# Stacked attentions: scores three batches ahead, row maxima split on GpSimd, the first two products with a subtraction of their own, stack copies begun sooner

## The chip, the cores and the metric

One Trainium2 chip, one core. The metric is device time in microseconds of one launch on that core; the time of a kernel is the median of several runs. The engines are TensorE (PE; PEld are its weight loads), VectorE (DVE), ScalarE (ACT), GpSimd (POOL) and SyncE (SP, which only issues DMAs here). SPq and ACTq are the DMA queues that SP and ACT issue to.

## The reference

A decoder of four layers, each of self-attention, cross-attention and a feed-forward part, on `x` (8, 128, 128) with a context of the same shape. Five of these parts are softmax attentions with 16 heads of 8 that go through one function of the kernel: the cross-attentions of all four layers and layer 3's self-attention.

```
L0, L1, L2 cross:  a = softmax(q k^T * scale)        # per batch and head, 128 x 128
L3 self:           a = softmax(where(mask, q k^T * scale, -inf))
L3 cross:          a = softmax(q k^T * scale - slope[head] * |i - j|)
out = (a v) @ Wo + bo ;  x = x + out                 # L2 works on exp(z - zmax) as v
```

q is a projection of the layer norm of x, k and v are projections of the context (of the layer norm of x in self-attention). The rest (latent attention, recurrence, three kinds of feed-forward) is not touched.

## The kernel before

The stages run one after the other: latent attention L0, cross L0, feed-forward L0, phase memory L1, cross L1, feed-forward L1, recurrence L2, cross L2, experts L2, self L3, cross L3, feed-forward L3. The five stacked attentions are calls of `stacked_attention` (L449 to L1032), which writes the order of each engine by hand, as a program for SP, PE, ACT, POOL and DVE, tied by semaphores. L0, L1 and L2 have neither mask nor bias; the code calls them `grouped`. Self L3 gets a mask, cross L3 a bias. Keys and values of the cross stages are made in earlier stages; self L3 makes its own.

**Stacks.** Queries and keys are split into three bf16 parts each (high, middle, low: a rounding, what is left, its rounding, what is left of that). Six of the nine products of parts are kept, and they are stacked along the contraction: 6 x 8 = 48 rows for a head. A stack has two tiles of 64 rows (`t`, 0 and 1; each holds 8 of the 16 heads) and the batches in two halves `h` of four. DMAs of 64 KB copy the parts into the stacks (L520, one `queue.dma_start` for a part, a term and a half), tile 0 issued by SP, tile 1 by ACT. The parts of the queries are made by ACT (L483 high, L770 middle) and DVE (L487 rest, L996 low). ACT's program makes the high and middle parts of both halves first and then issues its 12 copies (L768 to L781); SP issues each as soon as its part is there. In self L3 the keys are stacked too, for all eight batches at once, between the queries of half 0 and of half 1: 18 issues for each queue.

**A batch.** `scores(b, h)` (L612, PE) fills four PSUM banks with scores of half the heads, `largest` (L862, DVE) takes the row maxima, `split` (L874 to L880, DVE, four steps of 128x16) makes three bf16 parts of them, `turn_peaks` (L624, PE) transposes these, `take_peaks` (L736, ACT) copies them out of PSUM, and SP copies them by DMA (L551) into rows 48 to 50 of the query stack, under which the key stack has rows of minus one. `turned(b, h)` (L642, PE) then multiplies keys by queries again, with 51 rows, so that transposed scores less the maximum come out; `exponential` (L748, ACT) takes the exponential, `weigh` (L662, PE) multiplies with the values, `normalise_grouped` or `normalise` divides by the sums. With a mask, PE adds it to the scores by extra matmuls (L605) and DVE masks the exponentials (`keep_allowed`); with a bias DVE adds it (`bias_turned`, L888, and for the maxima PE).

**Orders.** PE: scores of batches 0 and 1, `turn_peaks(0)`, then for each batch b the loop of L703 to L719. Scores are two batches ahead there:

```
for b in range(B):
    turned(b, 0); turn_peaks(b + 1)
    scores(b + 2, 0); weigh(b - 1, 1)
    turned(b, 1); scores(b + 2, 1)
    weigh(b, 0)
```

DVE (L1007 to L1032): `largest` of both halves and `split` for batches 0 and 1; then, for each b, `largest(b + 2, 0)`, `largest(b + 2, 1)`, `split(b + 2)` and the normalisation of b - 1. ACT (L791 to L807): `take_peaks(0)`, then `exponential(b, 0)`, `take_peaks(b + 1)`, `exponential(b, 1)`. POOL, in the stage: the low part of the keys in self L3, the bias in cross L3, no step of the loops. In cross L0 more steps for a later stage (`prepare`) lie in the programs.

## Time and profile before

| | |
|---|---|
| median of 3 runs | 873.42 us (872.66 to 874.88) |
| profiled execution | 872.53 us, its span 870.6 us, mean granted TensorE clock 0.699 |
| PE busy | 551.5 us, 63% of the span (PEld 305.2 us, 35%) |
| DVE busy | 549.7 us, 63% |
| ACT busy | 342.1 us, 39% |
| POOL busy | 165.4 us, 19% |

The busy shares are means over stages of different kinds: what bounds a stage is read in that stage, from the waits, the timeline (one line for a run of like instructions: start, length, engine, line, operation, shapes, count, idle time before and what ended it) and the windows (busy time of each engine in a stretch). In the cross stages the loops run from the first exponential of batch 0 to the last of batch 7; the stretch ahead of them is the layer norm, the projection, the splitting and the copies.

### The profile page before, as it was taken

The numbers are of one execution on the slowest core, as the hardware profiler recorded it, in microseconds if no ns is written. First come the engines' busy times: TensorE is split into PE (matmuls) and PEld (weight loads), VectorE is DVE, ScalarE is ACT, GpSimd is POOL, SyncE is SP. The second block draws the span as 40 slices with busy tenths as digits, with TensorE's granted clock in tenths as the row PEclk, the third lists the DMA queues.
The fourth block names the chain that finished last, engine by engine and source line by source line (L and its number), as shares of the span: only waits on it lengthen the run. The fifth ranks groups of instructions, "written<-read, shape, count | busy, mean of one in ns | idle before, by whom it ended". The sixth has DMA issues, their size and how long they took to land. (4 is left out here: it accounts for less than half of the span.)

```text
span 870.6 us, 13152 instructions
## 1 busy us (share of the span) xinstructions
PE 551.5 (63%) x5101; PEld 305.2 (35%) x5110; DVE 549.7 (63%) x1173; ACT 342.1 (39%) x556; POOL 165.4 (19%) x121
## 2 busy tenths in 40 slices
PE   5999963773671437447545446489976587467654
PEld 2365541442321314323333224243343243323322
DVE  4798954776587458687000358557765587468667
ACT  3156643545465224354232324433322234223435
POOL 2894430000107100013000000005641200300010
PEclk9799975555695556756555557679987577758755
DMA  9300112000002020002000020000002211110000
GB/s 373 159 1 1 37 42 74 4 4 0 0 3 74 1 74 4 3 0 69 11 2 2 11 65 4 2 1 0 1 0 82 74 39 40 34 41 4 3 1 24
DMA packets 20156, 29.63 MB, mean 34 GB/s; under 512 B 3774, under 2 KB 15614, under 8 KB 19454
## 3 DMA queue, kind: packets, MB, share of 16 engines
q1 hardware_dynamic: 15342, 24.08, 8.1%
q10 hardware_dynamic: 4752, 4.72, 1.7%
q8 instruction: 40, 0.66, 0.3%
q14 instruction: 22, 0.18, 0.1%
HBM read 11.56 MB, written 0.52 MB: 14 GB/s over the span
## 5 line engine op out<-in xcount | busy, mean ns | idle before, releaser
L862 DVE TENSOR_REDUCE row_max<-psum 128x8 f32<-128x1024 f32 x80 | 96.4, 1218 | 58.4 <-PE psum L612 57.8
L748 ACT ACTIVATE probsT<-psum 128x1024 f32<-128x1024 f32 x64 | 65.6, 1024 | 81.3 <-PE psum L642 80.8
L338 POOL TENSOR_TENSOR residual<-residual,weights_L 128x1024 f32<-128x1024 f32 x7 | 15.0, 2147 | 270.5 <-DVE normed L309 186.2
L642 PE MATMUL psum<-scratch 51*128 51x128 bf16 x640 | 42.9, 275 | 33.7 <-DMA scratch<-peaksT 30.2
L612 PE MATMUL psum<-scratch 48*128 48x128 bf16 x640 | 43.8, 281 | 30.5 <-DMA scratch<-scratch 26.3
L2258 PE MATMUL psum<-normedT_padded,weights_L 128*128 128x512 f32 x128 | 62.3, 631 | 0.0
L2073 PE MATMUL psum<-scratch,weights_L 128*32 128x8 f32 x1016 | 37.5, 211 | 37.1 <-ACT scratch L2115 37.1
L327 PE MATMUL psum<-weights_C,normed 128*128 128x128 f32 x80 | 20.4, 421 | 47.3 <-DVE normed L309 47.3
L2041 DVE TENSOR_TENSOR residual<-residual,psum 128x1024 f32<-128x1024 f32 x1 | 1.2, 1220 | 76.1 <-PE psum L2086 76.1
L612 PEld LDWEIGHTS psum<-scratch 48*128 48x128 bf16 x640 | 27.2, 122 | 59.7 <-issue 52.0
L642 PEld LDWEIGHTS psum<-scratch 51*128 51x128 bf16 x640 | 24.5, 116 | 60.7 <-DMA scratch<-peaksT 42.1
L2115 ACT ACTIVATE scratch<-psum 128x8 f32<-128x8 f32 x128 | 22.8, 178 | 57.7 <-PE psum L2073 55.9
L662 PE MATMUL psum<-probsT,mean_values 128*18 128x128 f32 x768 | 44.7, 374 | 0.3
L2073 PEld LDWEIGHTS psum<-scratch,weights_L 128*32 128x32 f32 x1016 | 25.5, 140 | 52.6 <-ACT scratch L2115 49.6
L2238 POOL TENSOR_TENSOR scratch<-scratch 128x512 f32<-128x512 f32 x28 | 35.6, 1271 | 43.7 <-DVE scratch L2216 43.7
L1105 POOL TENSOR_TENSOR scratch<-scratch,weights_C 128x512 f32<-128x512 f32 x32 | 36.9, 1177 | 18.5 <-PE psum L1257 18.4
L2307 ACT ACTIVATE scratch<-psum,weights_L 128x512 f32<-128x512 f32 x32 | 22.0, 687 | 43.5 <-PE psum L2258 42.0
L1257 PE MATMUL psum<-scratch 128*128 128x512 f32 x64 | 33.6, 653 | 1.0 <-POOL scratch L1105 1.0
L2258 PEld LDWEIGHTS psum<-normedT_padded,weights_L 128*128 128x128 f32 x128 | 24.1, 198 | 27.9 <-issue 24.6
L2209 DVE SCALAR_TENSOR_TENSOR scratch<-psum,weights_L,scratch 128x512 f32<-128x512 f32 x32 | 24.0, 750 | 15.1 <-ACT scratch L2307 15.1
L327 PEld LDWEIGHTS psum<-weights_C,normed 128*128 128x128 f32 x80 | 13.9, 212 | 54.3 <-DVE normed L309 27.4
L662 PE MATMUL psum<-probsT,values 128*18 128x128 f32 x512 | 29.2, 367 | 3.7 <-DVE probsT L897 3.6
(360 smaller groups left out, 1227.2 us busy)
## 6 DMA issues: line engine op xcount, KB each, us to landing
scratch<-scratch SPq DMA_DIRECT2D x34, 128.0 KB
scratch<-scratch SPq DMA_DIRECT2D x60, 64.0 KB
scratch<-scratch ACTq DMA_DIRECT2D x60, 64.0 KB
weights_L<-in_L SPq DMA_DIRECT2D x1, 3160.0 KB, 19.1
weights_L<-in_L SPq DMA_DIRECT2D x1, 2561.0 KB, 24.7
weights_L<-in_L SPq DMA_DIRECT2D x1, 1958.0 KB, 13.1
weights_L<-in_L SPq DMA_DIRECT2D x1, 1476.0 KB, 6.9
scratch<-ternary_L SPq DMA_DIRECT2D x10, 128.0 KB
```

Of the source, the lines that this page charges most:

```text
L327: last = pe.transpose(by_batch(h)[:, i], normed[:, HB * h + i], ident)
L612: last = pe.matmul(by_batch(2 * h + t)[:, i], tile_of(query_stack, t, HB * h + i, b), tile_of(key_stack, t, HB * h + i, b), start=alone, s ...
L642: last = pe.matmul(by_batch(4 + t)[:, i], tile_of(key_stack, t, HB * h + i, b, stack_rows + PARTS), tile_of(query_stack, t, HB * h + i, b, ...
L662: last = pe.matmul(psum[LAT * i:LAT * i + 2 * (HD + 1), sums_bank(b), h * T:(h + 1) * T], values[:, b, 2 * i + h if grouped else HB * h + ...
L748: act.activation(flat(probsT[:, heads]), banks(4, 2) if bias is None else flat(biased_scores[:, heads]), ACT.Exp, scale=scale if bias is N ...
L862: vec.tensor_reduce(out, psum[:, 2 * h:2 * h + 2, :].rearrange("p t (i k) -> p t i k", k=T), AXIS_X, ALU.max).then_inc(half_max, 1)
L1105: last = pool.tensor_tensor(k_heads[:, 4 * g:4 * g + 4], k_rot[:, g, b:b + 1].broadcast_to([128, 4, T]), W("C", "latent_mask").unsqueeze(2 ...
L1257: last = pe.matmul(bank(quad), q_mapped[:, quad, b], k_heads[:, 4 * quad:4 * quad + 4], start=True, stop=True)
L2073: last = pe.matmul(banks(2, 2)[32 * j:32 * j + 32, t * B:(t + 1) * B], W("L2", "wh", 32 * j, 32), states[:, t - 1], start=False, stop=True ...
L2209: stt(out=gated[u % 3], in0=by_batch(pair), scalar=bias, in1=sig[u % 3], op0=ALU.add, op1=ALU.mult).then_inc(vec_done, V.step(f"g{u}"))
L2238: pool.tensor_tensor(total_at, total_at, part[u % 3], ALU.add).then_inc(pool_done, G.step(f"a{u}"))
L2258: last = pe.matmul(bank(2 * (u % 3) + j), W("L2", "experts", at, 128), half(normedT, h), start=True, stop=True)
```

## The change

- **Copies.** Only the high part of the queries' half 0 (and in self L3 the high part of the keys) is still made by ACT. DVE makes the other parts (`query_parts_steps`, `key_parts_steps`). SP and ACT issue their copies in one order (`stack_copies`): half 0 with all its parts, then half 1. In self L3 the key copies are divided in halves of batches too, 24 issues for a queue instead of 18; batches 4 to 7 wait for the second half alone.
- **First two batches (`direct = 2`).** The parts of their maxima no longer go into the query stack. `turned` contracts 48 rows and then adds, by twice as many matmuls, the negative maxima straight from `peaksT`, multiplied by `peak_rows` (rows that select a head with minus ones, made once in cross L0 by four small DVE steps).
- **Order of PE.** Scores run three batches ahead instead of two, `turn_peaks` two ahead, and the start of the loop is written out. ACT takes the peaks two ahead. DVE takes the maxima three ahead; they alternate between two buffers (`stack_max`).
- **Split.** The four steps of `split` move from DVE to GpSimd. The parts are laid out for 128 rows instead of 48 in `peak_parts` (zeroed once), so that `turn_peaks` has 128 columns and `take_peaks` copies 128 rows.

```
+            direct = 2
+            def placed(b):
+                return 32 * (len(range(direct + (direct + b) % 2, B, 2)) * n + (b - direct) // 2 + 1)
...
             def peaks_bank(b):
-                return 7 - b % 2 if grouped else 7
+                return 6 + b % 2 if grouped and b != 2 else 7
...
+def stack_copies(queue, t):
+    for h in range(2):
+        for m in range(PARTS):
+            stack_queries_of(queue, m, h, t)
+            if not early:
+                stack_keys_of(queue, m, h, t)
...
-                    for b in range(B):
+                    for b in range(direct, B):
                         sync.wait_ge(peaks_copied, done + b + 1)
...
     scores:
+                        if b == HB and h == 0 and not early:
+                            pe.wait_ge(keys_stacked_second, 16 * 2 * TERMS)
...
     turned:
+                        if h == 0 and b < direct:
+                            pe.wait_ge(peaks_copied, done + b + 1)
+                        elif h == 0:
+                            pe.wait_ge(peaks_placed[b % 2], placed(b))
...
+                        rows = stack_rows if b < direct else stack_rows + PARTS
...
+                        if b < direct:
+                            for i in range(HB):
+                                for t in range(2):
+                                    tile, pair = slice(TILE * t, TILE * t + PARTS * HH), HB * h + i
+                                    last = pe.matmul(by_batch(4 + t)[:, i],
+                                                     peak_rows[tile, pair:pair + 1].broadcast_to([PARTS * HH, T]),
+                                                     peaksT[tile, b % 2], start=False, stop=i == HB - 1)
...
     PE's order:
                     turn_peaks(0)
-                    for b in range(B):
+                    turned(0, 0)
+                    scores(2, 0)
+                    turn_peaks(1)
+                    turned(0, 1)
+                    scores(2, 1)
+                    weigh(0, 0)
+                    scores(3, 0)
+                    scores(3, 1)
+                    for b in range(1, B):
                         turned(b, 0)
-                        if b + 1 < B:
-                            turn_peaks(b + 1)
+                        if b == 1:
+                            turn_peaks(2)
+                        if b + 3 < B:
+                            scores(b + 3, 0)
+                        weigh(b - 1, 1)
                         if b + 2 < B:
-                            scores(b + 2, 0)
-                        if b:
-                            weigh(b - 1, 1)
+                            turn_peaks(b + 2)
                         turned(b, 1)
-                        if b + 2 < B:
-                            scores(b + 2, 1)
+                        if b + 3 < B:
+                            scores(b + 3, 1)
...
     ACT:
                     def take_peaks(b):
                         act.wait_ge(peaks_turned, done + b + 1)
-                        if done + b >= 2:
-                            act.wait_ge(peaks_placed[b % 2], 32 * ((done + b) // 2))
+                        if b >= direct + 2:
+                            act.wait_ge(peaks_placed[b % 2], placed(b - 2))
+                        elif b >= 2:
+                            act.wait_ge(turned_made, 2 * (done + b) - 2)
...
+                    act.wait_ge(pe_done, P.after("q0"))
+                    part(act, half(query_parts[:, 0], 0), by_batch(6), q_b).then_inc(act_done, A.step("qhigh0"))
                     if not early:
...
+                        part(act, key_parts[:, 0], by_batch(4, 2), k_b).then_inc(act_done, A.step("khigh"))
+                    stack_copies(act, 1)
...
                         exponential(b, 0)
-                        if b + 1 < B:
+                        if b < 2:
                             take_peaks(b + 1)
+                        if b and b + 2 < B:
+                            take_peaks(b + 2)
...
     POOL, after its other steps:
+                    def split(b):
+                        high, mid, low = (peak_parts_of(j) for j in range(PARTS))
...
+                        pool.wait_ge(half_max, 2 * (done + b) + 2)
+                        if done + b:
+                            pool.wait_ge(peaks_turned, done + b)
+                        pool.tensor_copy(high, whole).then_inc(part_made, 1)
+                        pool.wait_ge(part_made, at + 1)
+                        pool.tensor_tensor(left, whole, high, ALU.subtract).then_inc(part_made, 1)
+                        pool.wait_ge(part_made, at + 2)
+                        pool.tensor_copy(mid, left).then_inc(part_made, 1)
+                        pool.wait_ge(part_made, at + 3)
+                        pool.tensor_tensor(low, left, mid, ALU.subtract).then_inc(peaks_split, 1)
+                    for b in range(B):
+                        split(b)
...
     DVE:
+                    def query_parts_steps(h):
+                        high, mid, low = (half(query_parts[:, m], h) for m in range(PARTS))
+                        left = half(query_rest, h)
+                        if h:
+                            vec.wait_ge(pe_done, P.after("q1"))
...
+                        else:
+                            vec.wait_ge(act_done, A.after("qhigh0"))
+                        rest(vec, left, by_batch(6 + h), q_b, high).then_inc(vec_done, V.step(f"qrest{h}"))
+                        vec.wait_ge(vec_done, V.after(f"qrest{h}"))
+                        vec.tensor_copy(mid, left).then_inc(vec_done, V.step(f"qmid{h}"))
+                        vec.wait_ge(vec_done, V.after(f"qmid{h}"))
+                        vec.tensor_tensor(low, left, mid, ALU.subtract).then_inc(vec_done, V.step(f"qlow{h}"))
...
+                        peak_rows_steps()
+                    query_parts_steps(0)
                     if not early:
-                        key_rest_step()
+                        key_parts_steps()
+                    query_parts_steps(1)
...
                     for b in range(B):
-                        more = b + 2 < B
+                        more = b + 3 < B
...
+                        if b == 0:
+                            largest(2, 0)
...
+                        if b and more:
+                            largest(b + 3, 0)
...
-                            split(b + 2)
+                        if b == 0:
+                            largest(2, 1)
+                            largest(3, 0)
+                            largest(3, 1)
+                        elif more:
+                            largest(b + 3, 1)
```

## Rows read from the trace of the kernel before

**Rows 1.** Waits of the whole run: engine and line, us in total, times, longest us

```profile
PE psum L642 <- DMA scratch<-peaksT: 30.2, 24, 3.1
...
PE psum L612 <- DMA scratch<-scratch: 26.3, 3, 9.0
```

**Rows 2.** Busy us by window, cross L1's loop: PE, PEld, DVE, ACT, POOL, PEclk, DMA, GB/s

```profile
322.90:357.00 34.10, 25.27 (x439) 15.37 (x438) 26.19 (x66) 16.46 (x22) 0.00 (x0) 0.65 0.02 4
```

**Rows 3.** Timeline, cross L1's copies and first scores: start us, us, engine, line, operation

```profile
305.63 8.90 SPq L520 DMA_DIRECT2D scratch<-scratch  x12
...
307.61 1.46 DVE L996 TENSOR_TENSOR scratch<-normed,scratch 128x512 bf16<-128x512 f32 x2
...
307.73 8.58 ACTq L520 DMA_DIRECT2D scratch<-scratch  x12
...
314.92 1.04 PE L612 MATMUL psum<-scratch 48*128 48x128 bf16 x16 [8.73 <-DMA scratch<-scratch]
```

**Rows 4.** Busy us by window, cross L1, between ACT's first copy and the scores

```profile
307.70:314.90 7.20, 0.00 (x0) 0.01 (x1) 1.55 (x3) 0.62 (x1) 0.00 (x0) 0.59 0.47 142
```

**Rows 5.** Timeline, cross L1: first copy-out, first product, first and last exponential of half 0

```profile
319.15 0.26 ACT L736 CAST peaksT<-psum 48x128 bf16<-48x128 f32 x1 [1.53 <-PE psum L624]
...
322.23 0.61 PE L642 MATMUL psum<-scratch 51*128 51x128 bf16 x8 [3.12 <-DMA scratch<-peaksT]
...
322.88 1.02 ACT L748 ACTIVATE probsT<-psum 128x1024 f32<-128x1024 f32 x1 [3.47 <-PE psum L642]
...
356.33 1.02 ACT L748 ACTIVATE probsT<-psum 128x1024 f32<-128x1024 f32 x1 [1.73 <-PE psum L642]
```

**Rows 6.** Timeline, PE: cross L1's loop at either level; self L3's mask matmuls

```profile
327.55 0.61 PE L612 MATMUL psum<-scratch 48*128 48x128 bf16 x8
...
328.09 1.06 PE L662 MATMUL psum<-probsT,values 128*18 128x128 f32 x16
...
329.08 0.61 PE L642 MATMUL psum<-scratch 51*128 51x128 bf16 x8
...
338.58 0.63 PE L662 MATMUL psum<-probsT,values 128*18 128x128 f32 x16
...
695.39 1.03 PE L605 MATMUL psum<-mask,ident 128*128 128x512 bf16 x2
```

**Rows 7.** Groups by line and form: busy us, mean ns, idle before and releaser

```profile
L862 DVE TENSOR_REDUCE row_max<-psum 128x8 f32<-128x1024 f32 x80 | 96.4, 1218 | 58.4 <-PE psum L612 57.8
...
L874 DVE CAST peak_parts<-row_max 128x16 bf16<-128x16 f32 x40 | 7.0, 175 | 1.4
...
L790 ACT ACT_TABLE_LOAD x5 | 6.4, 1283 | 32.5 <-issue 32.4
```

**Rows 8.** Groups of GpSimd by line and form: busy us, mean ns, idle before

```profile
L432 POOL TENSOR_TENSOR values<-values,weights_L 128x128 f32<-128x128 f32 x8 | 5.2, 683 | 0.0
...
L432 POOL TENSOR_TENSOR mean_values<-mean_values,weights_L 128x128 f32<-128x128 f32 x8 | 3.3, 450 | 0.0
...
L827 POOL CAST scratch<-scratch 128x1024 bf16<-128x1024 f32 x1 | 1.0, 1037 | 0.1
```

**Rows 9.** Timeline, self L3: ACT's copies, rounding of the keys, first and last exponential

```profile
662.79 4.13 ACTq L520 DMA_DIRECT2D scratch<-scratch  x6
...
666.96 1.01 ACT L483 CAST scratch<-psum 128x1024 bf16<-128x1024 f32 x1 [3.56 <-PE psum L573]
...
674.79 5.37 ACTq L520 DMA_DIRECT2D scratch<-scratch  x6
...
689.04 1.02 ACT L748 ACTIVATE probsT<-psum 128x1024 f32<-128x1024 f32 x1 [3.38 <-PE psum L642]
...
734.46 1.02 ACT L748 ACTIVATE probsT<-psum 128x1024 f32<-128x1024 f32 x1 [1.32 <-PE psum L642]
```

**Rows 10.** Timeline, cross L3: first and last exponential of half 0

```profile
775.40 1.06 ACT L748 ACTIVATE probsT<-scratch 128x1024 f32<-128x1024 f32 x1 [4.69 <-DVE scratch L888]
...
820.83 1.06 ACT L748 ACTIVATE probsT<-scratch 128x1024 f32<-128x1024 f32 x1 [2.83 <-DVE scratch L888]
```

## What the change does to the time: the prediction

> **What bounds the kernel now.** I read the waits of the whole run first. In them the product of keys and queries (L642, `turned`) stands still for 30.2 us on the copies that put the row maxima into the query stack, and the first scores (L612) for 26.3 us on the stack copies [rows 1]. Both belong to the five stacked attentions: cross L0, L1 and L2 without mask or bias ("grouped"), self L3 with a mask, cross L3 with a bias. Then I read the stretch of one grouped loop: at a mean clock of 0.65 PE is busy 25.27 of 34.1 us and VectorE 26.19; its 66 instructions are 12 reductions, 24 steps of the split and 30 of the normalisation [rows 2]. By their mean times [rows 7] the reductions take 14.6 and the split 4.2, so the normalisation takes about 1.2 a batch. VectorE's load is thus 2.44 + 0.7 + 1.2 = 4.3 a batch, 4.5 with its gaps, and seven intervals from batch 0 to batch 7 take 33.45 us, 4.8 each [rows 5]: VectorE and a PE at the lower of its two levels (1.2 of 2.4 GHz) share the bound. At that level a half of the scores holds PE for 0.54 us (its start to the next group's) and a half of the weighing for 0.99 [rows 6].
>
> **Copies begun sooner.** In cross L1 SP issues its first stack copy at 305.63, right behind the first part of the queries, ACT its own only at 307.73, behind four of its own steps; 12 issues there last 8.58, 0.715 each, and the scores start at 314.92 [rows 3]. The first half's copies are six on each queue, so ACT's sixth issue ends last. With the later parts moved to VectorE, ACT issues from 305.63. The queue would stop only if VectorE's middle part came after three issues (2.1 us); rest and rounding are two steps of at most about 0.75 each, as L996 shows 0.73 for this shape [rows 3], so they are covered. Gain 2.1. The same pair of rows stands in cross L0, L2 and L3, 2.5, 1.7 and 2.5 apart. Sum for the three grouped stages 6.3. Work added on VectorE (three steps, four tiny ones in L0) lies where it waits for these copies.
>
> **First two batches without the copy.** In L1 the peaks are copied out at 319.15, the product starts at 322.23 after 3.12 of waiting, the exponential at 322.88, 7.96 after the first scores [rows 5]. After the change, counted from the first scores: two reductions end at 3.0 (0.6 + 2 x 1.2); the split on GpSimd takes S; turning and copy-out take 0.6; the product now has twice as many matmuls, about 1.05, and 0.15 of handoff.
>
> S is not in the trace. Four dependent steps of 128x16. The lower bound of a step is VectorE's 0.175 [rows 7]; the upper one GpSimd's own steps of 128x128, 0.45 and 0.68, which read eight times as much [rows 8]. I take 0.2 with 0.07 of handoff, S = 1.1, near the lower end, because 128x1024 takes 1.04 there [rows 8], about 0.001 an element, so most of 0.45 is elements. Bounds of S: 1.0 and 3.0. The first exponential then comes at 6.2, a gain of 1.7 in each of the four cross stages (2.7 of wait gone, 0.5 of extra matmuls and 0.5 of slower split and handoffs paid): 5.1 for the grouped three.
>
> **Scores three ahead, split off VectorE.** PE's order in a grouped batch becomes two halves each of products, scores (0.54) and weighing (0.99) and one turn (0.2): 4.3, with the overlap of neighbours 4.2 at the lower level; the weighing shows 0.63 in place of 1.06 at the upper one [rows 6]. VectorE's load falls to 3.7, 3.9 with gaps. The wait on the copied peaks goes: they are taken two batches ahead, and the 2.8 us from copy-out to product [rows 5] fit in one period. The new loop runs through the split: maxima of b+2, S, turn 0.2, product 0.54, scores of b+3 0.61, reduction 1.22, handoffs 0.2: S + 2.8 = 3.9. So PE is late next, 4.2 a batch; a third of the time at the upper level would give 4.1, which I leave to the range. Filling costs: between the first exponentials of batches 0 and 2 PE must do six halves of scores (3.2), three products with subtraction (3.15) and one without (0.5), three weighings (3.0), three turns (0.6), and waits about 1.0 for exponentials: 11.5. Draining gains: the last two intervals have no scores, and the pair product (0.65), exponential (1.02), handoff (0.2) twice makes 3.75. Seven intervals: 11.5 + 3 x 4.2 + 2 x 3.75 = 31.6 for 33.45, a gain of 1.85 in each, 5.5 for three. L0's extra tables stay where they were.
>
> **Self L3.** Keys are now stacked in halves: 24 issues on each queue for 18. Before, six issues of 4.13 stood ahead of ACT's rounding of the keys, which ended at 667.97 [rows 9]; without them it ends near 663.9, and 24 x 0.715 end at 681.0, 0.8 later than the 680.16 of now. Table load 1.28 [rows 7], copy-out 0.26 and product 1.2 follow, with handoffs: first exponential near 684.5 for 689.04 [rows 9], gain 4.5. If issues go at 0.90, as six do with both queues full [rows 9], they end at 685.5 and nothing is left of it. Intervals: the mask's matmuls add 1.03 to every half of scores at the lower level [rows 6], so the fill is 16.9 of PE there and about 13.5 of VectorE at the upper; I take 15.0. A batch is 6.7 of PE at the lower level and 5.5 of VectorE at the upper; I take 6.2. The drain goes through exponential, mask, weighing and product, 4.3 to 5.2; I take 4.8. Sum 15.0 + 18.6 + 9.6 = 43.2 for 45.4 [rows 9], gain 2.2. Together 6.7.
>
> **Cross L3.** Copies 2.5, first batch 1.7; intervals 15.4 + 3 x 6.2 + 2 x 4.5 = 43.0 for 45.4 [rows 10], gain 2.4. Together 6.6.
>
> **Waits added.** ACT's copy-out of batch 3 waits for the second product of batch 1; behind it stands that product's exponential, which waits for it anyway, so it costs the copy-out, 0.26 [rows 5], once a stage, inside the fill. PE's turn waits for GpSimd, and behind it stand product and exponential: that is the loop above. On SP the peak copies stand behind six more issues in self L3, which end before batch 2 needs them. GpSimd's own work there ends before the first split.
>
> **The Trainium skill, weighed.** In these rows a GpSimd step of 128x128 took 0.45 and 0.68 us, so neighbours on VectorE may cost it half again [rows 8]. The Trainium skill (GPSIMD Engine Reference, Specifications) says that GpSimd shares its SBUF interfaces with VectorE and contends with instructions that have two SBUF inputs; the normalisation and the mask step are such. By that rule S would be 1.7 and more beside them. The rows agree as far as they go; no row has the small step beside such a neighbour.
>
> **Rivals.** *Contention (12%):* each step slowed by 0.68 to 0.45, S = 1.7 to 2.0: first batches lose 0.75 on average five times, the grouped loop is 4.7, half a microsecond more in nine intervals: 8 to 9 us, 852. *Steps dear in themselves:* if a step costs what the larger ones do, S = 3.0, the grouped loop is 5.8 (+14) and the first batches lose 9.5, L3's loops 3: 870. From about 0.8 us a step (S = 3.2) the loss exceeds the whole gain, and at 1.04, the only cast on GpSimd in these rows [rows 8], S = 4.4 gives some 60 of loss, 903, slower. For it speaks that all spans on GpSimd are rough; against it, 0.45 for eight times the data. Chance 5% between 858 and 870, 4% slower. *The copies gain nothing (10%):* if the DMA engines and not the queue's issues set the start, the scores start as before: 6.3, 2.5 and about 4 are lost, 856. Against it: while both queues issue, the engines' share is only 0.47 [rows 4]. The Trainium skill (Trainium Kernel Development and Optimization, Key Constraints) says that all queues run on the same 16 DMA engines, and issuing from several only saves issue time: by that rule this rival holds where the engines are full; a share of 0.47 says they are not. *Clock (9%):* if the upper level is granted for most of the loops (their mean is 0.65 now [rows 2]), VectorE bounds every batch: in a grouped stage 0.9 less in three batches of 3.9, 0.9 in the drain and 1.5 in the fill, three times; in L3 13.5 + 16.5 + 8.4 = 38.4 for 43, twice: 19 us more, 824.
>
> **How the numbers follow.** Gains: copies 6.3, first batches 5.1, grouped intervals 5.5, self L3 6.7, cross L3 6.6: 30.2. The profiled execution took 872.53, so 842.3; the median shown, 873.42, lies 0.9 above it, so 843. The forecast (60%) covers 832 to 850: at the lower level throughout, L3's intervals are 16.9 + 20.1 + 10 = 47 for 43, some 7 us more in both stages together, and 832 takes half of what the clock could give. With the rivals up to 858, and most of the clock case, the range is 830 to 858. A difference of 0.3%, 2.6 us, is about what a measurement of this kernel can tell from none. Faster 0.94, same 0.02, slower 0.04.
>
> **What would show it.** Right: the wait of L642 on the peak copies near zero; scores about 2 us sooner behind the layer norm in the cross stages; GpSimd's split steps near 0.2 us, four within 1.1; intervals of 4.2 or less in the grouped loops; batches 0 to 2 slower than before. Wrong: PE's turn waiting on GpSimd in each batch; ACT still issuing copies in self L3 beyond 684; scores starting as late as before.

## The result and the profile after

The changed kernel takes 825.22 us, median of four runs (822.6 to 828.25), the kernel before 873.04 in the runs beside it: a ratio of 0.945, 95% interval 0.941 to 0.950. That is 18 us below the 843 forecast and under the range of 830 to 858. The profiled span fell from 870.6 to 821.1, by 49.5 for the 30.2 of the sum; the mean granted clock rose from 0.699 to 0.741.

The page's busy times, after:

```profile
PE 532.9 (65%) x5261; PEld 300.1 (37%) x5270; DVE 536.0 (65%) x1034; ACT 331.8 (40%) x540; POOL 203.9 (25%) x281
```

PE's waits in the stacked attentions, after (us in total, times, longest; L659 and L667 are the product L642 of before, L626 the scores L612, L638 the turn L624):

```profile
PE psum L626 <- DMA scratch<-scratch: 22.1, 3, 7.8
...
PE psum L659 <- ACT probsT L775: 13.1, 23, 2.2
...
PE psum L638 <- POOL peak_parts L864: 10.5, 20, 1.2
...
PE psum L659 <- ACT peaksT L763: 4.1, 5, 2.7
```

The 30.2 us in which the product waited for the copied peaks [rows 1] are gone: no wait of L659 on a DMA is left. In their place stand 13.1 on the exponentials, 10.5 on GpSimd's split and 4.1 on the copy-out. The wait for the stack copies is 22.1 for 26.3.

Where the time went, by stage, from the timelines: from the layer norm's sums (VectorE, L302 before, L305 after) to the first exponential, and from there to the first exponential of batch 7; in brackets the gain that the prediction had.

| stage | to the first exponential, before, after | gain | batch 0 to 7, before, after | gain |
|---|---|---|---|---|
| cross L0 | 25.01, 19.75 | 5.26 (4.2) | 36.50, 31.94 | 4.56 (1.85) |
| cross L1 | 24.40, 20.42 | 3.98 (3.8) | 33.45, 29.20 | 4.25 (1.85) |
| cross L2 | 23.90, 20.94 | 2.96 (3.4) | 33.38, 28.51 | 4.87 (1.85) |
| self L3 | 35.06, 30.86 | 4.20 (4.5) | 45.42, 39.73 | 5.69 (2.2) |
| cross L3 | 27.74, 24.25 | 3.49 (4.2) | 45.43, 37.69 | 7.74 (2.4) |
| sum | | 19.9 (20.1) | | 27.1 (10.2) |

So the part ahead of the loops came out as forecast in its sum, and the whole surplus of 17 us lies in the loops. That the sum agrees is in part luck: in the cross stages the sooner copies gave 7.0 us for 8.8, and the first batches 8.7 for 6.8. The other 2.5 of the span are the experts stage, 4.1 shorter, less small differences elsewhere; nothing here touches that stage, and it takes 86.3 to 90.5 in the profiled executions of all the kernels below.

The loops in windows, cross L1 of after divided at batch 2, and the same for cross L2 (columns: length, busy time of PE, PEld, DVE, ACT, POOL with counts, granted clock, DMA share, GB/s):

```profile
309.90:321.26 11.36, 10.56 (x161) 6.62 (x161) 7.47 (x7) 4.58 (x8) 2.16 (x11) 0.50 0.01 3
...
321.26:339.10 17.84, 14.04 (x296) 8.93 (x296) 14.36 (x36) 11.31 (x15) 3.13 (x15) 0.83 0.02 6
...
495.42:506.79 11.37, 10.57 (x161) 6.63 (x161) 7.47 (x7) 4.58 (x8) 2.09 (x11) 0.50 0.01 4
...
506.79:523.93 17.14, 12.26 (x296) 7.84 (x296) 14.24 (x36) 11.30 (x15) 3.13 (x15) 0.96 0.02 5
```

Against [rows 2], where the mean was 0.65: the first two intervals (the fill) ran wholly at the lower level, although PE was busy 10.56 of 11.36; behind it the mean was 0.83 and 0.96 (PE's matmuls became shorter at about 327 and 508), while VectorE was busy 14.36 of 17.84. The same in the timeline of PE, half a batch of cross L1 at the lower level and half a batch behind the rise (start us, us, engine, line, operation):

```profile
322.78 0.61 PE L659 MATMUL psum<-scratch 51*128 51x128 bf16 x8
...
323.18 0.64 PE L626 MATMUL psum<-scratch 48*128 48x128 bf16 x8
...
323.75 1.06 PE L686 MATMUL psum<-probsT,values 128*18 128x128 f32 x16
...
328.68 0.40 PE L659 MATMUL psum<-scratch 51*128 51x128 bf16 x8 [0.42 <-ACT probsT L775]
...
328.90 0.41 PE L626 MATMUL psum<-scratch 48*128 48x128 bf16 x8
...
329.23 0.63 PE L686 MATMUL psum<-probsT,values 128*18 128x128 f32 x16
```

The lengths of the lower level are those of [rows 6], 0.61 and 1.06; behind the rise they are 0.40 and 0.63.

### The profile page after: what moved, and what is told of

The parts are those of the page before. It is cut to its first block and busy times, and to the rows that moved or that the text cites. A ratio compares the mean times of both kernels' runs of the same rounds, so it can differ in the third digit from the quotient of the medians.

```text
span 821.1 us, 13535 instructions
## 1 busy us (share of the span) xinstructions
PE 532.9 (65%) x5261; PEld 300.1 (37%) x5270; DVE 536.0 (65%) x1034; ACT 331.8 (40%) x540; POOL 203.9 (25%) x281
## 5 line engine op out<-in xcount | busy, mean ns | idle before, releaser
L936 DVE TENSOR_REDUCE stack_max<-psum 128x8 f32<-128x1024 f32 x80 | 95.3, 1216 | 37.0 <-PE psum L626 36.9
L775 ACT ACTIVATE probsT<-psum 128x1024 f32<-128x1024 f32 x64 | 65.6, 1026 | 43.8 <-PE psum L667 21.6
L858 POOL CAST peak_parts<-stack_max 128x16 bf16<-128x16 f32 x40 | 8.8, 221 | 237.2 <-DVE stack_max L936 237.2
L626 PE MATMUL psum<-scratch 48*128 48x128 bf16 x640 | 40.6, 268 | 26.4 <-DMA scratch<-scratch 22.1
L330 PE MATMUL psum<-weights_C,normed 128*128 128x128 f32 x80 | 19.9, 414 | 47.4 <-DVE normed L312 47.4
L659 PE MATMUL psum<-scratch 51*128 51x128 bf16 (+1 forms) x640 | 37.8, 248 | 18.9 <-ACT probsT L775 13.1
L341 POOL TENSOR_TENSOR residual<-residual,weights_L 128x1024 f32<-128x1024 f32 x7 | 15.1, 2150 | 127.0 <-DVE normed L312 88.5
L626 PEld LDWEIGHTS psum<-scratch 48*128 48x128 bf16 x640 | 25.3, 115 | 51.9 <-issue 45.5
L686 PE MATMUL psum<-probsT,mean_values 128*18 128x128 f32 x768 | 37.0, 321 | 1.9 <-ACT probsT L775 1.5
L659 PEld LDWEIGHTS psum<-scratch 51*128 51x128 bf16 (+1 forms) x640 | 22.3, 106 | 34.4 <-issue 15.0
```

Of the source, the lines that this page charges most:

```text
L330: last = pe.transpose(by_batch(h)[:, i], normed[:, HB * h + i], ident)
L626: last = pe.matmul(by_batch(2 * h + t)[:, i], tile_of(query_stack, t, HB * h + i, b), tile_of(key_stack, t, HB * h + i, b), start=alone, s ...
L659: last = pe.matmul(by_batch(4 + t)[:, i], tile_of(key_stack, t, HB * h + i, b, rows), tile_of(query_stack, t, HB * h + i, b, rows), start= ...
L686: last = pe.matmul(psum[LAT * i:LAT * i + 2 * (HD + 1), sums_bank(b), h * T:(h + 1) * T], values[:, b, 2 * i + h if grouped else HB * h + ...
L775: act.activation(flat(probsT[:, heads]), banks(4, 2) if bias is None else flat(biased_scores[:, heads]), ACT.Exp, scale=scale if bias is N ...
L936: vec.tensor_reduce(out, psum[:, 2 * h:2 * h + 2, :].rearrange("p t (i k) -> p t i k", k=T), AXIS_X, ALU.max).then_inc(half_max, 1)
```

## The experiments

Two theories were put up. Theory 1: the surplus is the clock. The level follows PE's own rests; the change takes away the rests that brought it down in every batch, and the loops then run at prices that the forecast had only as a rival. Theory 2: it is not; the new orders and loads make shorter batches at either level, and the forecast's 4.2 was simply too dear. Lengths of cross L1's loop (batch 0 to 7) are given for each kernel; before it was 33.45, after 29.20.

### Reach of the scores and place of the split

The changed kernel with the split back on VectorE:

```
-                    for b in range(B):        # POOL
-                        split(b)
+                            split(b + 3)      # DVE, behind largest(b + 3, 1)
```

> The changed kernel with the four steps of the split back on VectorE; all else as changed. VectorE's load in a grouped batch rises from 3.63 us (two reductions of 1.22 and a normalisation of 1.2) by four steps of 0.21, 0.83, to 4.46. Theory 1 (the clock: the surplus over the forecast comes because PE no longer stands still in the loop, so the upper level, once granted, stays): PE waits for VectorE again, the mean granted clock of cross L1's loop behind the third batch falls from 0.85 to below 0.75, and the time rises by 20 us or more, to 845. Theory 2 (the loops only became shorter through orders and loads, at any clock): VectorE bounds four steady intervals of five stages, 0.83 each, about 14 with the drain, 839, and the clock stays near 0.85. If the split's place does not matter: 825.

845.48 us, 20 lost. Cross L1's loop took 32.28. The total fits theory 1's 845, but the sign that it named did not come in cross L1: behind the third batch's first exponential the clock was 0.84, not below 0.75, and over the whole loop it was what the changed kernel had. In windows, this kernel's loop and its part behind the fill:

```profile
310.95:343.23 32.28, 24.82 (x451) 15.47 (x453) 26.72 (x71) 15.99 (x21) 0.00 (x0) 0.71 0.02 5
...
322.86:343.23 20.37, 14.20 (x296) 8.84 (x296) 17.04 (x51) 11.31 (x14) 0.00 (x0) 0.84 0.02 6
```

And the changed kernel's loop:

```profile
309.90:339.10 29.20, 24.61 (x451) 15.55 (x453) 21.83 (x42) 15.89 (x22) 5.29 (x26) 0.70 0.02 5
```

There the loss is mostly VectorE's load, as theory 2 had it: the two intervals from batch 4 to batch 6 took 4.46 and 4.67 for 3.23 and 3.62. In the other four stages the clock behind the fill did fall: 0.65 for 0.89 in cross L0, 0.75 for 0.96 in cross L2, 0.74 for 0.86 in self L3, 0.76 for 0.93 in cross L3.

What the level alone costs can be read at the end of cross L1's loop. The clock rose there at about 325 and fell back at 339, after PE had waited 1.74 for VectorE ahead of the last turn. Behind that, batches 6 and 7 issue the same instructions as in the changed kernel, with no split left, at the lower level. The timeline of this kernel:

```profile
339.68 1.02 ACT L775 ACTIVATE probsT<-psum 128x1024 f32<-128x1024 f32 x1 [0.79 <-PE psum L659]
...
340.76 0.61 PE L659 MATMUL psum<-scratch 51*128 51x128 bf16 x8
...
341.30 1.06 PE L686 MATMUL psum<-probsT,values 128*18 128x128 f32 x16
...
343.23 1.02 ACT L775 ACTIVATE probsT<-psum 128x1024 f32<-128x1024 f32 x1 [0.79 <-PE psum L659]
```

And of the changed one:

```profile
335.97 1.02 ACT L775 ACTIVATE probsT<-psum 128x1024 f32<-128x1024 f32 x1 [0.58 <-PE psum L659]
...
337.05 0.40 PE L659 MATMUL psum<-scratch 51*128 51x128 bf16 x8 [0.55 <-ACT probsT L775]
...
337.38 0.63 PE L686 MATMUL psum<-probsT,values 128*18 128x128 f32 x16
...
339.10 1.02 ACT L775 ACTIVATE probsT<-psum 128x1024 f32<-128x1024 f32 x1 [0.58 <-PE psum L659]
```

From the exponential of batch 6 to that of batch 7 it is 3.55 against 3.13, by the level alone. So this run has both theories' mechanisms in it and does not decide between them.

With PE's, ACT's and VectorE's loops in the order of before (scores two ahead), the split on GpSimd:

```
-                        if b + 3 < B:
-                            scores(b + 3, 0)
+                        if b + 1 < B:
+                            turn_peaks(b + 1)
+                        if b + 2 < B:
+                            scores(b + 2, 0)
```

> The changed kernel with the loop orders of the kernel before on PE, ACT and VectorE: scores and maxima two batches ahead, peaks taken one ahead; the split stays on GpSimd, the first two products keep their own subtraction, the copies begin as changed. Theory 1: products wait for the copied peaks again (24 waits of up to 3.1 us before), PE stands still in each batch and the clock alternates; 12 to 20 us lost, 837 to 845, granted clock of the loops below 0.75. Theory 2: only the wait on the copy comes back, 0.5 to 1.0 in six batches of three grouped stages: 9 to 18 lost with the clock unchanged. If the reach of three is for nothing: 825.

860.05, 35 lost, more than either theory had. And the fourth corner, both of these edits together:

```
-                            scores(b + 3, 0)
+                            scores(b + 2, 0)
...
+                            largest(b + 2, 1)
+                            split(b + 2)       # DVE
```

> The changed kernel with scores and maxima two batches ahead as before and the split back on VectorE: what is left of the change is the sooner copies and the first two products' own subtraction. It closes a square: reach three or two, split on GpSimd or VectorE; so far 825 (three, GpSimd), 845 (three, VectorE), 860 (two, GpSimd). If the two parts add up: 880. If GpSimd's split only pays because a reach of three hides its 1.06 against VectorE's 0.83 and its wait: here it was in the way, and this kernel takes 850 to 857 (862.6 of the copies alone less some 8 for the first products).

860.62, neither the 880 of two parts that add up nor the 850 to 857 of a split on GpSimd that was only in the way. The square: reach two 860.6 (VectorE) and 860.1 (GpSimd), reach three 845.5 and 825.2. With a reach of two the split's place is worth nothing, with three it is worth 20; the reach is worth 15 with the one and 35 with the other. What stands in the way at two is PE's order: the turn of the maxima lies ahead of the next scores, and PE waits in it for GpSimd (e2):

```profile
PE psum L638 <- POOL peak_parts L853: 33.7, 36, 2.5
...
PE psum L659 <- DMA scratch<-peaksT: 8.8, 11, 1.4
```

33.7 us in 36 waits, against 10.5 in 20 in the changed kernel. With the split on VectorE the turn waits as long, 33.3 us in 32 waits, for VectorE (e9). So the split on GpSimd, with its 1.06 for VectorE's 0.83, pays only where something hides it.

How much it has to hide was tried with the first step of the split repeated four times:

```
+                        for j in range(5):
+                            if j:
+                                pool.wait_ge(part_made, at + j)
                             pool.tensor_copy(high, whole).then_inc(part_made, 1)
```

> The changed kernel with the first step of the split repeated four times on GpSimd, each waiting for the one before: eight dependent steps instead of four, S from 1.06 to about 2.2. By the prediction's loop (S + 2.8) a grouped batch takes 5.0 instead of 3.9 to 4.2: the first exponentials 1.1 later five times (5.5), and the steady batches 0.8 or more in three to four batches of five stages: 845 and more, with PE standing still on the split and the clock below 0.75. If three batches of reach hide S, only the first exponentials pay: 831 and the clock as before.

855.36, 30 lost. The prediction's loop through the split is borne out by two batches (S + 2.8 is 5.0; cross L1's took 4.79 and 4.80 behind the fill, the next two 4.17 and 4.47), PE waits 33.6 us in 36 waits on GpSimd as with a reach of two, and the clock of cross L1's loop is 0.60. The prediction had put the point where a dear split makes the change a loss at an S of 3.2; twice S already gives back 30 of the 48.

### The clock

The kernel before, with work added and nothing taken away, ahead of each product of half 0:

```
+                        if h == 0:
+                            for i in range(HB):
+                                for t in range(2):
+                                    pe.matmul(by_batch(4 + t)[:, i], ident16[:], ident16[:], start=True, stop=True)
                             pe.wait_ge(peaks_placed[b % 2], 32 * ((done + b) // 2 + 1))
```

> The kernel before, with 8 extra matmuls of 128x128, whose product is thrown away, on PE ahead of each product of half 0, where PE waits for the copied peaks. If the clock alone explains the surplus, whatever the order: the granted clock of the loops rises from 0.6-0.75 to 0.85 and more, and some 15 us are gained, 858. If the old order cannot use the clock (VectorE's 4.5 a batch and the wait for the copies bound it at either level): the clock rises, but the time stays within 5 us of 873. If the extra work only adds to PE's load at the lower level: 0.5 in 40 batches, up to 20 lost, 893.

860.69 for 871.43 in the same set: 11 us gained by useless work, where 15 was expected. The clock of the loops rose, and cross L1's loop fell to 31.39. Cross L1's and self L3's loops in windows, before:

```profile
322.88:356.33 33.45, 24.62 (x427) 14.98 (x431) 26.19 (x66) 15.81 (x22) 0.00 (x0) 0.65 0.02 4
...
689.04:734.46 45.42, 37.30 (x459) 17.18 (x458) 37.14 (x62) 17.93 (x27) 0.00 (x0) 0.69 0.12 35
```

And with the filling:

```profile
320.87:352.26 31.39, 24.09 (x483) 15.92 (x486) 25.82 (x66) 15.86 (x22) 0.00 (x0) 0.89 0.02 4
...
680.75:723.97 43.22, 35.30 (x519) 19.06 (x523) 37.05 (x62) 17.82 (x28) 0.00 (x0) 0.86 0.13 40
```

0.65 rose to 0.89 and 0.69 to 0.86. Cross L1's batches behind the first took 4.38 to 4.54, which is the 4.5 of VectorE with its gaps that the prediction had read: the old order could use the clock only down to there.

A like filling, ahead of each turn of the maxima, in the kernel with a reach of two and the split on GpSimd:

```
+                        if b >= 2:
+                            for _ in range(10):
+                                pe.matmul(psum[0:128, peaks_bank(b), 2 * T:3 * T], ident16[:], ident16[:], start=True, stop=True)
                         pe.wait_ge(peaks_split, done + b + 1)
```

> The kernel with reach two and the split on GpSimd (860), with 10 extra thrown-away matmuls of 128x128 on PE ahead of each turn of the maxima from batch 2 on, where PE stood still on GpSimd for 33.7 us in 36 waits. Nothing is shortened: reach, split and waits are as in that kernel. Theory 1 (the level follows PE's rests, and makes the surplus): its loops, at 0.50 in cross L1, rise to 0.85 and more, and the chain through PE (product 0.61 to 0.40, scores 0.61 to 0.40, weighing 1.06 to 0.63) takes 4.3 for 5.2 a batch: 15 to 25 gained, 835 to 845. Theory 2 (orders and loads, not the clock): 860, or up to 15 more for the extra work.

849.03 for 860.05. Cross L1's loop without the filling, in a window:

```profile
315.80:351.74 35.94, 30.07 (x451) 17.75 (x455) 22.48 (x42) 15.98 (x21) 5.26 (x26) 0.50 0.02 4
```

And with it:

```profile
315.99:348.12 32.13, 24.42 (x511) 16.83 (x515) 22.12 (x42) 15.65 (x22) 5.30 (x26) 0.88 0.02 4
```

35.94 at 0.50 becomes 32.13 at 0.88 (the last four batches took 4.32 to 4.35, 4.3 was expected), with 60 more matmuls; the changed kernel needs 29.20. So neither theory alone. Of the 35 us between a reach of two and of three this filling gives back 11, less than the 15 to 25 expected; with the clock up, the wait for the copied peaks came back (21.6 us in 20 waits of L663). That 11 is all that the level is worth there is not shown: the five loops ran at 0.74 to 0.92, and the filling takes PE's time too.

Then the fill, at 0.50 in the changed kernel. First 12 thrown-away matmuls of 128x512 (5 in self L3) while PE waits for the stack copies:

```
+                    def warm(count):
+
+                        for _ in range(count):
+                            pe.matmul(by_batch(0), ident16[:], over_batches(ident16[:], HB), start=True, stop=True)
...
+                        if b == 0 and h == 0 and early:
+                            warm(12)
                         if b % HB == 0 and h == 0:
                             pe.wait_ge(queries_stacked[b // HB], 16 * 2 * TERMS * (n + 1))
```

> The changed kernel with 12 extra matmuls of 128x512 on PE (5 in self L3), whose product is thrown away, while PE waits for the stack copies ahead of the first scores of each stage; nothing of the rest is moved. At the lower level they take about 0.5 each, 6 us in a wait of 7. Theory 1: PE comes to the first scores without a pause and the upper level is granted earlier, in the fill, which stood at 0.50 in all three grouped stages; the fill of 11.4 becomes 8 to 9.5, and the time falls by 8 to 14, to 811 to 817. If something else than PE's own rest sets the level, the fill stays at 0.50 and 11.4, and the time is 825, or up to 2 later where the extra matmuls overrun the copies.

825.67: nothing. The trace says why; and the second try, with 29 to 36 of them and more between the first scores and the first product, answers it:

```
+                            if early:
+                                warm(0, {"L0": 31, "L1": 29, "L2": 29, "L3": 36}[pack])
...
+                        if b == 1 and not prepare:      # scores of batch 1
+                            warm(4, (5, 3)[h] if grouped else 1)
...
+                        if b == 0 and not prepare:      # first turn; 2 to 10 more ahead of the first product
+                            warm(4, 4 if grouped else 3)
```

> The changed kernel with thrown-away matmuls of 128x512 in the whole wait for the stack copies (29 to 36 in the cross stages, 10 in self L3) and some in the waits between the first scores and the first product (not in L0). In the run with 12 the upper level was granted during them (12 took 2.75), PE then rested 4.2 and the scores ran at the lower level again. Theory 1 (the level follows PE's rests): without this rest the scores and the fill run at the upper level; the fill of 11.4 becomes 8 to 9.5 in the grouped stages, the time falls by 6 to 12: 813 to 819. If the fill is bound by VectorE and the handoffs, not by PE: the clock rises and the time stays at 823 to 827. Where the level falls all the same, the extra matmuls cost twice their time: up to 10 lost.

819.42 (817.58 to 822.32). PE in cross L1 ahead of the scores, in the timeline with 12 (the window ends at 305 and shows ten of the sixteen scores, which took 1.03 in all):

```profile
297.64 2.75 PE L595 MATMUL psum<-ident 128*128 128x512 bf16 x12
...
304.60 0.71 PE L633 MATMUL psum<-scratch 48*128 48x128 bf16 x10 [4.20 <-DMA scratch<-scratch]
```

And with 29:

```profile
297.17 6.42 PE L595 MATMUL psum<-ident 128*128 128x512 bf16 x29
...
303.88 0.62 PE L637 MATMUL psum<-scratch 48*128 48x128 bf16 x16 [0.29 <-DMA scratch<-scratch]
```

The fill in a window, with 12:

```profile
310.61:321.96 11.35, 10.55 (x161) 6.61 (x161) 7.47 (x7) 4.57 (x7) 2.15 (x11) 0.50 0.02 5
```

And with 29:

```profile
309.29:319.10 9.81, 7.42 (x161) 4.76 (x159) 7.52 (x8) 4.69 (x8) 2.63 (x13) 0.90 0.01 4
```

The 12 ran at the upper level themselves (2.75 us, 0.23 each), PE then rested 4.20, and scores and fill were at the lower level. Without that rest the scores began at the upper level, the fill had 0.90 and took 9.81 for 11.36. With some ahead of each turn of the maxima too, and in cross L0:

```
+                        for _ in range({1: 6, 3: 12}.get(b, 4 if b else 0)):
+                            pe.matmul(psum[0:128, peaks_bank(b), 2 * T:3 * T], ident16[:], ident16[:], start=True, stop=True)
                         pe.wait_ge(peaks_split, done + b + 1)
```

> The changed kernel with thrown-away matmuls in all the places of the run with the long warming, now in cross L0 too, and 4 to 12 of 128x128 ahead of each turn of the maxima, where PE waits for GpSimd. In that run (819.4) the level fell again in cross L1 behind a wait of 1.14 for the split of batch 3. Theory 1: it stays; 1.5 gained in the fill of L0 and about 1 in each of the others, 812 to 816. If the fills are bound by VectorE and the split by then: 819, or up to 4 more for the extra work.

813.88 (811.43 to 817.41), ratio 0.934 to before: faster than both kernels. Cross L1's loop in a window:

```profile
306.78:333.48 26.70, 21.21 (x489) 14.13 (x489) 21.55 (x42) 15.99 (x21) 5.62 (x27) 1.00 0.02 5
```

It ran at 1.00 throughout and took 26.70 for 29.20, its fill 9.60. VectorE, busy 21.55 of that, is the busiest engine left.

So filling PE's rests raised the level in all four kernels in which the filling lay in the loop or reached up to the first scores. What the runs do not give is a rule by which the level could be read off PE's busy time: the fill of the changed kernel stayed at 0.50 with PE busy 10.56 of 11.36, and cross L1's loop in e2 at 0.50 with 30.07 of 35.94, while the kernel before had 0.65 with 24.62 of 33.45. Why is open.

### Copies and first two batches

The kernel before with the copies alone as in the change (`stack_copies`, `query_parts_steps`, `key_parts_steps`):

```
-                    for m in range(PARTS):
-                        stack_queries_of(act, m, 0, 1)
+                    stack_copies(act, 1)
```

> The kernel before with the copies alone as in the change: the queries' and keys' later parts on VectorE, ACT issuing from the start, keys of self L3 in halves; split, orders and products as before. By the prediction's terms the copies are worth 2.5, 2.1, 1.7 and 2.5 in the cross stages and 4.5 in self L3, 13.3 in all: 860, with the first exponentials that much sooner behind the layer norm and the loops as before. If the DMA engines set the start: 873. If the sooner start only moves the alternation of the clock in the loops, the time differs from 860 by the loops' share, up to 5 either way.

862.59 for 870.78 in the same set, 8.2 gained against 13.3 by the terms; the profiled spans are 10.1 apart, but 4.1 of that is the experts stage, which this edit does not touch. The first exponentials came 1.9, 1.4, 1.2 and 0.3 sooner behind the layer norm in the cross stages and 0.9 in self L3, where 4.5 was put down: there the first copy-out of the peaks stands behind ACT's 24 issues, and the product waits 6.5 for the copied peaks. Only with the first batches' own subtraction do the sooner copies reach the exponential of self L3 in full. The changed kernel without the first two batches' own subtraction:

```
-            direct = 2
+            direct = 0
```

> The changed kernel with every batch's maxima going through the query stack by DMA, the first two also (direct = 0), all else as changed. The first product then waits about 2.8 for the copy and saves 0.55 of matmuls twice, net 1.7 to 2.2 in each of five stages: 8.5 to 11, 835, if the clock of the later batches stays. If the longer rest of PE also delays the grant of the upper level, some 5 more: 840. If the wait is hidden behind scores of batches 2 and 3: 825.

837.77, three runs at 837 to 839 and one at 828: 12.6 lost for 8.5 to 11 expected. In cross L1 the first exponential came 2.2 later behind the layer norm and the loop was 1.2 shorter (28.04), since two products are cheaper; in self L3 and cross L3 it came 2.5 and 3.3 later. Its profiled execution is 14.1 longer: the later starts of the five stages are 12.2 of it, the loops give back 1.4 in all, and 3.8 are the experts stage, which the edit does not touch.

In the changed kernel the first scores came sooner in cross L0, L1 and L2, but in cross L3 only 0.6, from the first matmul of the one to that of the other (17.10 behind the layer norm's sums before, 16.50 after; the 0.2 of the expectation below sets the weight load ahead of the one matmul against the other matmul itself). There GpSimd's bias of 128x2048 (L837) runs beside VectorE's new rounding (L892). The step was moved ahead of the layer norm:

```
                     if bias is not None:
+                        pool.wait_ge(results_made, done)
                         pool.tensor_scalar(bias16, bias, 1.0 / scale, None, ALU.mult).then_inc(...)
                     if ob is not None:
                         add_bias(pool, ob)     # was ahead of it
```

> The changed kernel with one step of GpSimd moved: cross L3's bias of 128x2048 (5.37 us) runs before the layer norm, behind self L3's last batch, and not beside the splitting of the queries. In the changed kernel VectorE's new rounding of the queries' middle part, 128x512, took 3.35 us there and 0.43 in every other cross stage, and ended 0.27 behind that step; the first scores of cross L3 came 0.2 sooner behind the layer norm where 2.5 was forecast. If the two engines hold each other up: the rounding takes 0.43, the copies' last issue and the scores come 2 to 2.5 sooner (14.1 behind the layer norm's sums for 16.5), 823. If the engines of the copies set the start there, as one rival of the prediction had it: the rounding is quick and the scores still come 16.5 behind.

The timeline of the changed kernel (GpSimd's bias, VectorE's rounding, the first matmul of the scores):

```profile
715.33 5.37 POOL L837 TENSOR_SCALAR contextT<-weights_L 128x2048 bf16<-128x2048 f32 x1
...
717.62 3.35 DVE L892 CAST scratch<-normed 128x512 bf16<-128x512 f32 x1
...
726.24 0.63 PE L622 MATMUL psum<-contextT,ident 128*128 128x512 bf16 x1 [9.08 <-DMA scratch<-scratch]
```

And with the step moved:

```profile
705.12 5.37 POOL L836 TENSOR_SCALAR contextT<-weights_L 128x2048 bf16<-128x2048 f32 x1 [14.88 <-POOLq L545]
...
719.99 0.43 DVE L893 CAST scratch<-normed 128x512 bf16<-128x512 f32 x1
...
726.78 0.63 PE L622 MATMUL psum<-contextT,ident 128*128 128x512 bf16 x1 [6.65 <-DMA scratch<-scratch]
```

Its layer norm is 2.37 later in the span (712.11 for 709.74). The rounding takes 0.43 again, and the scores come 14.67 behind the layer norm's sums for 16.50, 2.4 sooner than in the kernel before: the two engines do hold each other up, and that, not the DMA engines, had eaten the gain. The whole stage became only 0.5 shorter (74.45 for 74.98): its batches took 38.60 for 37.69, so half of the 1.8 was given back in the loop (granted clock 0.84 for 0.91) and 0.4 behind it. The time, 825.06, is unchanged, where 823 was expected.

## Why the prediction was wrong, step by step

- **What bounds the loops.** Right: VectorE's load without the split is the floor. In the changed kernel at the upper level VectorE comes round in 3.63 us (its transposes of cross L1 at 328.88 and 332.51), for the 3.9 put down.
- **S on GpSimd.** Right: 1.06 in the grouped stages, four steps of 0.20 and 0.22, for 1.1. The rivals of dear steps fell. The rival of contention came true for the split in one place only, self L3, and its price was misread: the 0.68 of [rows 8] is a mean over steps of 0.44 and a few of up to 1.42, so a held step costs about 0.9 to 1 more and not half again (below).
- **Copies.** First scores behind the layer norm's sums came sooner by 3.3, 2.0, 1.1 and 0.6 in cross L0, L1, L2 and L3, for 2.5, 2.1, 1.7 and 2.5. The term for cross L3 failed on a resource, shown by e12, which has 2.4 there: the prediction had asked which engine waits for which, not which steps run beside a GpSimd step.
- **First two batches.** From first scores to first exponential cross L1 took 6.01 for 7.96 [rows 5], forecast 6.2. Right, and worth more in cross L3: 7.75 for 10.64, 2.9 where 1.7 was put down.
- **Fill.** 11.36, 11.36 and 11.37 in the grouped stages for 11.5, at the lower level as counted; self L3 14.71 for 15.0; cross L3 13.37 for 15.4.
- **Steady batches and drain.** This is the step that failed: "So PE is late next, 4.2 a batch; a third of the time at the upper level would give 4.1, which I leave to the range". At the lower level it was right: the one interval of cross L1 behind the fill that ran there, batch 2 to 3, took 4.13, with PE busy all of it. The same interval of cross L2, the same instructions at a mean of 0.80, took 3.53, and later ones 3.1 to 3.7. The five intervals behind the fill took 17.84 and 17.14 for 20.1, self L3's 25.02 for 28.2, cross L3's 24.32 for 27.6, and cross L0's loop was 2.7 shorter than its sum: 14.4 of the 17; the fills have the rest, 2.0 of it cross L3's, which ran at 0.87.
- **The clock as a rival.** It had 9% and 824, and 825.22 was measured. That the totals meet is in part luck, for its places were not right: it took 1.5 off each grouped fill, which stayed at 0.50, and 1.8 off the batches behind, which took 2.3 and 3.0 less in cross L1 and L2. The chance was the mistake, and a range that ended at 830, above this rival's own 824. The level was treated as something granted from outside, though the rows had a hint: PE stood still on L642 for 30.2 us [rows 1], the loop's clock was 0.65 [rows 2], and the change takes just that rest away. That work in PE's rests raises the level is shown by work without a use that makes the kernel before 11 us and the changed one 11 us faster (e4, e11), and by work that ended 4.2 us too soon and did nothing (e3). That the change raised it because it took the rests away is what theory 1 argues from this; no run isolates it. The Trainium skill (TensorE: Matmul & The Clock Gate, What's actually happening) says that the lower rate is the default and that activity releases it; and (HAM oscillation — how this bites in real kernels) that a loop which waits for transfers between short groups of matmuls falls back again and again. These runs agree in so far as cross L1's loop had 0.65 before and 1.00 in e11; the fill, at 0.50 with PE busy 10.56 of 11.36, does not show it.
- **Self L3's copies.** Right: first exponential 30.86 behind the layer norm's sums, by the prediction's 684.5 it was 30.5. ACT's issues ended 1.0 later than put down (28.0 behind the sums), and what follows them was 0.7 shorter.

What stays open: how the 35 us of the reach divide between orders and level in the two L3 stages, and why one of four runs without the first two batches' own subtraction was 9 us faster than the others (its granted clock was 0.746, theirs 0.714 to 0.725); what lifts the level in one stretch and not in another; and why the experts stage differs by 4 us between kernels that do not touch it.

## What to carry to other kernels

Where the granted clock is between its two levels in a loop, price the change at both, and let the range reach both. Ask whether the change removes or adds rests of PE: filling them raised the level here, and that was worth 11 us where no work and no wait was taken away. A cheap trial is to fill PE's waits with thrown-away matmuls up to the moment the real ones come; it tells whether the upper level is worth anything there before more is rebuilt. A step that moves to another engine pays only where an order hides it: reach three and GpSimd's split were worth 15 and nothing alone, 35 together.

## What the runs showed of the hardware

In some pairs of instructions VectorE and GpSimd held each other up, in both directions, for the rest of the other's instruction. In cross L3 VectorE's rounding took 3.35 beside GpSimd's 128x2048 and ended 0.27 behind it (e12 above). In cross L0 a step of 24x8 on VectorE (L902) took 2.32 beside GpSimd's L341, and 0.16 when it came again behind it. In self L3 the other way round: GpSimd's step of 128x16 took 1.07 beside VectorE's mask step on two SBUF operands (L954), as at least one step did in five of the eight splits there; in the grouped stages and in cross L3 it was 0.20. Not every such pair does: in the kernel before, VectorE's low part (L996), on two SBUF operands too, took 1.46 for its two steps beside the same GpSimd step of 5.37 (L820), as in cross L1 beside none [rows 3]. The lines of the changed kernel:

```profile
131.49 2.36 POOL L341 TENSOR_TENSOR residual<-residual,weights_L 128x1024 f32<-128x1024 f32 x1 [14.83 <-DVE weight_scales L1005]
...
131.55 2.32 DVE L902 SCALAR_TENSOR_TENSOR peak_rows<-ident 24x8 bf16<-24x8 bf16 x1
...
134.08 0.16 DVE L902 SCALAR_TENSOR_TENSOR peak_rows<-ident 24x8 bf16<-24x8 bf16 x1
...
671.36 0.20 POOL L858 CAST peak_parts<-stack_max 128x16 bf16<-128x16 f32 x1 [3.14 <-DVE stack_max L936]
...
671.70 1.23 DVE L954 TENSOR_TENSOR probsT<-probsT,weights_L 128x1024 f32<-128x1024 f32 x1
...
671.92 1.07 POOL L862 CAST peak_parts<-row_rest 128x16 bf16<-128x16 f32 x1
```

And of the kernel before:

```profile
753.25 5.37 POOL L820 TENSOR_SCALAR contextT<-weights_L 128x2048 bf16<-128x2048 f32 x1
...
757.14 1.46 DVE L996 TENSOR_TENSOR scratch<-normed,scratch 128x512 bf16<-128x512 f32 x2
```

GpSimd's eight steps of 128x128 behind the 0.68 of [rows 8], in the view of line 432 (ns: shortest, median, longest; first and last start), ran in part beside VectorE's steps of 128x1024 on two SBUF operands (L1773, L1775):

```profile
L432 POOL TENSOR_TENSOR values<-values,weights_L x8: 434/437/1424, 277.4 to 282.1; 128x128 f32<-128x128 f32 x8
```

The Trainium skill (GPSIMD Engine Reference, Specifications) says that the SBUF interfaces are shared with VectorE and that instructions with two SBUF inputs, or in a two-port mode, contend. The rows of L902 and L954 agree; that of L996, on two SBUF operands and not held up, does not; and whether the rounding, on one, ran in a two-port mode the trace does not show. A split of 1.06 took 1.9 to 2.0 where one of its steps met a mask step and 2.8 where two did, which lies within the prediction's bounds of S.
